# GPS layer on one core: edge sums in aligned runs of 32 nodes with a ones column per head, sixteen column-tiled products per block, the logit table in SBUF, and a rows stage on groups of seven tiles

## The chip, the cores and the metric

The kernel runs on one core of a Trainium2 chip. The metric is the device time of one execution in microseconds (us). TensorE is called PE, VectorE DVE, ScalarE ACT, GpSimd POOL and SyncE SP, as the profile does.

## The reference

A graph layer on 6250 nodes of 256 features and 206250 edges, sorted by destination. With xn the layer norm of x, it adds x, a graph attention over the edges, and a linear attention over the nodes; then a mixture of 8 experts, two for each node, is applied to the normed sum and added. The change touches the graph attention:

```python
h = einsum('nd,hdf->nhf', xn, W)                      # 4 heads of 64
e = leaky_relu(a_src[src] + a_dst[dst], 0.2)          # one logit per edge and head
alpha = softmax of e over the edges of one dst
out[dst] += h[src] * alpha                            # segment sum, then + bias
x = x + out + mix(xn);  x = x + experts(layernorm(x))
```

The kernel sums exp-weighted rows and the weights themselves for each node and divides afterwards.

## The kernel before

There are four stages with a barrier between them.

The node stage (line 175 on) normalizes the 49 tiles of 128 nodes, multiplies them by W and the q, k, v weights, and writes a row of each node to a table in DRAM (`node_table`: 256 features and 4 source logits, 1040 bytes). POOL clears `acc`, the SBUF accumulator, at L299 and L301; the second, of 128x12544, lies over the x tiles and so waits until `base_rows` is written. After the loop DVE works through the global maximum of the logits (L496 to L517), writes the destination logits as `dst_table` to DRAM (SP, L279 and L281), and goes on with the keys of the linear attention.

The edge stage (line 572 on) runs over 403 blocks of 512 edges (4 sub-blocks of 128). Three slots rotate. For block n:

- POOL issues four indirect gathers (L735), each of 128 rows of `node_table`. The gathers of block n wait until the products of block n-3 are done (`block_ps`) and until ACT has copied the indices (L749).
- SP loads the 32 rows of `dst_table` that begin at the block's first destination (L674).
- DVE makes a 0/1 mask of each edge against 32 destinations (L853) and a block-diagonal copy of the logit window (L856). PE transposes the mask (L800), ACT copies it back (L757), PE multiplies (L802): the destination logits of each edge.
- DVE adds and leaks the logits (L862 to L864), ACT takes exp (L763), DVE multiplies mask and exp in four instructions of 128x128 (L869) and sums them over the sub-blocks (L877).
- PE multiplies the gathered rows by the weights, eight products of 128x128x128 (L811; each float32 product is two passes in the trace), and the summed weights by ones (L815).
- DVE adds the result to `acc` in two instructions, two blocks later (L886). The window starts at an arbitrary node, so it is a byte address with a run-time offset.

After the loop a count of edges outside their window is read (L831, L992); a slow path (`any_order_stage`) runs if it isn't zero, and is skipped here.

The rows stage (line 1142 on) works on seven groups of seven tiles. `acc` holds features in partitions, so ACT copies each tile into four planes (L1308), PE transposes them (L1375), POOL scales the node's own row (L1263), and DVE joins them in pairs of tiles (L1458 to L1480). SP loads own row and base row of each tile (L1219, L1220). For each group, DVE then takes the moments (L555 to L560), ACT the square root (L1330), and DVE scale and shift (L1493, L1494). With that, ACT norms the seven tiles (L1316), PE transposes them (L1383), ACT copies them back (L1324) and PE computes the router logits (L1392). DVE routes (L1508 to L1539, with a count on PE, L1400), and POOL scatters the normed rows to the experts' lists, 14 indirect DMAs for each group (L1270), and waits until they have landed. DVE's order in the loop is: join group g, moments g, route g-1, scales g; at the end it is join 6, moments 6, scales 6, route 5, route 6.

The expert stage (line 1581 on) runs 56 tiles of 256 rows.

## Time and profile before

| | |
|---|---|
| time, median of 3 runs | 2994.07 us (2990.21 to 2996.14) |
| the profiled execution | 2993.34 us, span 2991.6 us |
| node stage | 0 to 218.5 us |
| edge stage | 218.5 to 2271.6 us |
| rows stage | 2274.6 to 2521.1 us (last scatter issued) |
| expert stage | 2535.2 to 2991.6 us |
| busy shares of the span | PE 73%, DVE 68%, POOL 63%, ACT 23% |
| mean granted TensorE clock | 0.803 of full |

The stages have different limits, so a share over the span says little; each stage is read by itself.

### The profile page before, as it was taken

How to read it: one execution, taken by the hardware profiler on the slowest of the kernel's cores; microseconds unless marked ns; L12 is line 12 of the kernel's file. 1: busy time of each engine (PE TensorE's matmuls, PEld its weight loads, DVE VectorE, ACT ScalarE, POOL GpSimd, SP SyncE). 2: the span in 40 equal slices, each digit the busy share in tenths (PEclk: the TensorE clock that was granted, in tenths of full speed). 3: DMA queues.
4: the chain of work that ended last, by engine and by line, in shares of the span. 5: the costliest groups of instructions: out<-in, count | busy, mean ns of one | idle time of the engine just before them, and what ended most of it. 6: DMA issues, size and time to landing. Idle time of an engine off the chain costs nothing. (4 is left out here: it accounts for less than half of the span.)

```text
span 2991.6 us, 53929 instructions
## 1 busy us (share of the span) xinstructions
PE 2193.3 (73%) x11750; PEld 1898.7 (63%) x11750; DVE 2049.2 (68%) x6681; ACT 689.5 (23%) x1961; POOL 1870.9 (63%) x1895
## 2 busy tenths in 40 slices
PE   4947777777777777777777777777774662999995
PEld 2736666666666666666666666666663551888884
DVE  6767888888888777777777777777775772333331
ACT  2421111111111122222222122222223771222221
POOL 0017777777777777777777777777773564344442
PEclk9977888888888768778787778778876555999997
DMA  5314444444444444444444444444445543788886
GB/s 166 110 31 109 115 116 115 115 116 115 115 115 116 114 129 131 133 131 133 132 132 132 132 122 106 106 107 107 107 107 137 157 147 111 205 214 218 217 213 179
DMA packets 302032, 397.24 MB, mean 133 GB/s; under 512 B 107248, under 2 KB 232436, under 8 KB 301736
## 3 DMA queue, kind: packets, MB, share of 16 engines
q0 software_dynamic: 98592, 242.29, 32.0%
q1 hardware_dynamic: 194688, 152.02, 17.0%
q10 hardware_dynamic: 8712, 2.53, 0.4%
q14 instruction: 31, 0.25, 0.0%
q8 instruction: 9, 0.15, 0.0%
HBM read 332.45 MB, written 70.62 MB: 135 GB/s over the span
## 5 line engine op out<-in xcount | busy, mean ns | idle before, releaser
L735 POOL DMA_INDIRECT region<-node_table,region x1612 | 1547.1, 960 | 495.3 <-issue 420.6
L811 PE MATMUL ps_p<-region 128*128 128x128 f32 x6448 | 1103.9, 342 | 0.0
L811 PEld LDWEIGHTS ps_p<-region 128*128 128x128 f32 x6448 | 1023.4, 249 | 0.0
L877 DVE TENSOR_REDUCE region<-region 128x128 f32<-128x512 f32 x403 | 419.6, 1041 | 12.6
L800 PE MATMUL ps_s<-ident,region 128*128 128x128 f32 x404 | 141.2, 350 | 384.6 <-DVE region L856 382.1
L763 ACT ACTIVATE region<-region 128x16 f32<-128x16 f32 x403 | 86.9, 216 | 1309.8 <-DVE region L864 1309.8
L800 PEld LDWEIGHTS ps_s<-ident,region 128*128 128x128 f32 x404 | 62.3, 154 | 472.0 <-DVE region L856 470.5
L869 DVE TENSOR_TENSOR region<-region 128x128 f32<-128x128 f32 x1612 | 359.4, 284 | 0.0
L1650 POOL DMA_INDIRECT sum_rows<-region,rows_of x112 | 174.7, 1560 | 270.1 <-DVE region L1749 245.3
L886 DVE TENSOR_TENSOR acc<-acc,ps_p 64x128 f32 x806 | 309.4, 384 | 47.0 <-issue 14.6
L802 PE MATMUL ps_s<-region 128*128 128x32 f32 x808 | 182.8, 311 | 148.0 <-ACT region L757 146.6
L802 PEld LDWEIGHTS ps_s<-region 128*128 128x128 f32 x808 | 135.9, 211 | 239.8 <-ACT region L757 237.2
L862 DVE TENSOR_TENSOR region<-region,ps_s 128x16 f32<-128x16 f32 x403 | 69.1, 172 | 296.6 <-DMA region<-node_table,region 278.0
L1747 DVE TENSOR_TENSOR region<-ps_ey,region 128x512 f32<-128x512 f32 x56 | 38.7, 692 | 243.5 <-PE ps_ey L1703 221.7
L1691 PE MATMUL ps_eu<-region 128*128 128x256 f32 x896 | 203.7, 381 | 0.0
L1703 PE MATMUL ps_ey<-region 128*128 128x256 f32 x896 | 202.4, 379 | 0.0
L815 PE MATMUL ps_p<-region,ones 128*128 128x128 f32 x806 | 200.5, 339 | 0.0
L757 ACT ACTIVATE region<-ps_s 128x128 f32<-128x128 f32 x404 | 111.9, 277 | 342.9 <-PE ps_s L800 342.9
L1703 PEld LDWEIGHTS ps_ey<-region 128*128 128x128 f32 x896 | 170.4, 190 | 23.0
L1691 PEld LDWEIGHTS ps_eu<-region 128*128 128x128 f32 x896 | 166.9, 191 | 20.5
L815 PEld LDWEIGHTS ps_p<-region,ones 128*128 128x128 f32 x806 | 162.1, 249 | 4.5 <-DVE region L877 1.9
L1664 ACT ACTIVATE region<-ps_eu,b1s 128x256 f32<-128x256 f32 x224 | 92.9, 471 | 259.9 <-PE ps_eu L1691 259.8
(252 smaller groups left out, 2212.2 us busy)
## 6 DMA issues: line engine op xcount, KB each, us to landing
region<-in_W_dram SPq DMA_DIRECT2D x112, 512.0 KB, 4.5
region<-node_table,region POOLq DMA_INDIRECT x1612
xe<-expert_in SPq DMA_DIRECT2D x56, 258.0 KB, 4.0
region<-dst_table SPq DMA_DIRECT2D x404, 4.0 KB
node_table<-acc SPq DMA_DIRECT2D x49, 130.0 KB, 2.0
acc<-in_x_dram SPq DMA_DIRECT2D x7, 896.0 KB, 15.6
base_rows<-acc SPq DMA_DIRECT2D x49, 128.0 KB, 1.7
mixed_rows<-o_row SPq DMA_DIRECT2D x49, 128.0 KB
```

The costliest lines, as they stand in the source:

```text
L735: pool.indirect_dma_start(out=rows[:, s, j, :], out_offset=None, in_=table[:, :], in_offset=bass.IndirectOffsetOnAxis(ap=idx[:, s * SUB + ...
L757: act.activation(maskT[:, s, :], ps_s[s][:, 0:P], ACT.Copy).then_inc(maskT_ready, 1)
L800: pe.transpose(ps_s[s][:, 0:P], mask[:, s].rearrange("p j w -> p (j w)"), ident[:, :]).then_inc(maskT_ps, 1)
L802: pe.matmul(ps_s[s][:, P:P + SUB * 8], maskT[:, s, :], dblk[:, s].rearrange("p j c -> p (j c)"), start=True, stop=True).then_inc(dlog_ps, 1)
L811: pe.matmul(ps_p[s][:, y * P:(y + 1) * P], rows[:, s, j, y * P:(y + 1) * P], wts[:, s, j, :], start=j == 0, stop=j == SUB - 1)
L815: pe.matmul(strided(ps_p[s], 2 * P, 192), ones[:, :], wsum[:, s].rearrange("p (a b) -> p a b", a=2), start=True, stop=True).then_inc(block ...
L869: m = dve.tensor_tensor(wts[:, s, j, :].rearrange("p (h w) -> p h w", h=G_HEADS), bcast(mask[:, s, j, :], 1, G_HEADS), bcast(ex[:, s, j, : ...
L877: dve.tensor_reduce(wsum[:, s, :], wts[:, s].rearrange("p j c -> p c j"), AX.X, ALU.add).then_inc(wsum_ready, 1)
L886: m = dve.tensor_tensor(a, a, quads(ps_p[s], half), ALU.add)
L1650: pool.indirect_dma_start(out=sum_rows[:, :], out_offset=bass.IndirectOffsetOnAxis(ap=rows_of[:, s % MS, b:b + 1], axis=0), in_=ye[:, s % ...
L1691: m = pe.matmul(ps_u[2 * (s % 2) + f // 2][:, (f % 2) * MT:(f % 2 + 1) * MT], w1s[:, s % WS, c, f * P:(f + 1) * P], xeT[:, s % 2, c, :], s ...
L1703: m = pe.matmul(ps_y[s % 2][:, b * DIM:(b + 1) * DIM], hidT[:, s % 2, c, b * P:(b + 1) * P], w2s[:, s % WS, c, :], start=c == 0, stop=c == ...
```

## The change

The accumulator now has the nodes in partitions: one run of 32 aligned nodes is a column of 65 values (64 features and a one, `HC`) in each head's 32 partitions. The table's row gets a ones column per head: 4*65 + 4 = 264 values, 1056 bytes, so the sum of weights comes out of the same product and both L877 and L815 go. A block's window of 32 destinations now may cross two aligned runs; `here` says for each partition which run it belongs to, and the window's destination logits and its sums are each done in two halves, scaled by `here[0]` and `here[1]`. The logit windows for all runs are built once in SBUF (`dblk`, at the end of the node stage: four matmuls and four DVE products of 128x1568), and `dst_table`, its two writes and the 404 loads of the edge loop go. PE and DVE read the run's number from SBUF into a register in each block.

```diff
-ROW = DIM + G_HEADS
+HC = F_HEAD + 1
+ROW = G_HEADS * HC + G_HEADS
 # node stage, POOL and ACT
-            pool.memzero(acc[:, used[0]:]).then_inc(consts, 1)
-            pool.wait_ge(base_out, 16 * TILES)
-            pool.memzero(acc[:, 0:TILES * DIM]).then_inc(consts, 1)
+            pool.memset(hrow[:, :, 0:G_HEADS * HC], 1.0).then_inc(consts, 1)
-                act.activation(hrow[:, s, :], ps_h[s][:, 0:DIM + 8], ACT.Copy, scale=un_scale[:, at(n)]).then_inc(h_ready, 1)
+                act.activation(hrow[:, s, 0:G_HEADS * HC].rearrange("p (h f) -> p h f", f=HC)[:, :, 0:F_HEAD],
+                               ps_h[s][:, 0:DIM].rearrange("p (h f) -> p h f", f=F_HEAD), ACT.Copy, scale=un_scale[:, at(n)])
+                act.activation(hrow[:, s, G_HEADS * HC:], ps_h[s][:, DIM:DIM + 8], ACT.Copy,
+                               scale=un_scale[:, at(n)]).then_inc(h_ready, 1)
 # node stage, DVE after L517 (PE makes ps_q with four matmuls spread x drow, each 128x392)
-            own.do(dve.memset(tmp[:, 0:8], 0.0))
+            own.do(dve.memset(dblk[:, ACC_C - 1, :], 0.0))
+            own.do(dve.tensor_copy(spread..., bcast(ident...)))
+            for c4 in range(SUB):
+                dve.wait_ge(drow_ps, c4 + 1)
+                own.do(dve.tensor_tensor(dblk[:, c4:ACC_C - 1:SUB, :]..., bcast(ps_q[c4 % 2][:, 0:TILES * 8]..., 2, SUB),
+                    bcast(bm, 1, TILES), ALU.mult))
+                dve.sem_inc(drow_ready, 1)
 # edge stage, ACT
-            act.memzero(acc[:, TILES * DIM:g["node_used"][0]]).then_inc(zeroed_a, 1)
+            act.memzero(acc[:, 0:ACC_C * HC]).then_inc(zeroed, 1)
+            act.wait_ge(here_ready, 1)
-                act.activation(maskT[:, s, :], ps_s[s][:, 0:P], ACT.Copy).then_inc(maskT_ready, 1)
+                for k in range(2):
+                    m = act.activation(maskT[:, s, k, :], ps_s[s][:, 0:P], ACT.Copy, scale=here[:, k, at(n)])
+                m.then_inc(maskT_ready, 1)
 # edge stage, PE
+                c = pe.value_load(column[0:1, at(n)], min_val=0, max_val=ACC_C - 2)
-                pe.matmul(ps_s[s][:, P:P + SUB * 8], maskT[:, s, :], dblk[:, s].rearrange("p j c -> p (j c)"), ...)
+                for k in range(2):
+                    m = pe.matmul(ps_s[s][:, 2 * P:2 * P + SUB * 8], maskT[:, s, k, :], dblk[:, bass.ds(c + k, 1), :].squeeze(1),
+                                  start=k == 0, stop=k == 1)
-                for y in range(2):
-                    for j in range(SUB):
-                        pe.matmul(ps_p[s][:, y * P:(y + 1) * P], rows[:, s, j, y * P:(y + 1) * P], wts[:, s, j, :], ...)
-                pe.wait_ge(wsum_ready, n + 1)
-                pe.matmul(strided(ps_p[s], 2 * P, 192), ones[:, :], wsum[:, s]..., ...).then_inc(block_ps, 1)
+                for j in range(SUB):
+                    for h in range(G_HEADS):
+                        m = pe.matmul(ps_p[s][h * WIN:(h + 1) * WIN, 0:HC], wts[:, s, j, h, :],
+                                      rows[:, s, j, h * HC:(h + 1) * HC], start=j == 0, stop=j == SUB - 1)
+                m.then_inc(block_ps, 1)
 # edge stage, DVE: before the loop column, offset, dst & 31, dif, here; in the loop
-                (mask) (dblk window) (four products of 128x128) (TENSOR_REDUCE into wsum)
+                (mask) dve.tensor_tensor(wts[:, s], bcast(mask[:, s], 2, G_HEADS), bcast(ex[:, s], 3, WIN), ALU.mult)
-                for half in range(2): tensor_tensor(a, a, quads(ps_p[s], half), ALU.add)
+                for k in range(2):
+                    a = acc3[:, bass.ds(c + k, 1), :].squeeze(1)
+                    m = dve.scalar_tensor_tensor(out=a, in0=ps_p[s][:, 0:HC], scalar=here[:, k, at(n)], in1=a,
+                                                 op0=ALU.mult, op1=ALU.add)
```

In the rows stage the sums go through DRAM to come to one node per partition: SP writes them to `agg_rows`, in four DMAs for each group whose runs are 65 values, 260 bytes, and loads them back with the own rows and the base rows, three DMAs of seven tiles each. The planes on ACT, their transposes on PE and the scaling on POOL go; DVE joins seven tiles in five instructions. The buffers of the loads are double.

```diff
+            def to_rows(gr):
+                for h in range(G_HEADS):
+                    sp.dma_start(agg_rows[at(gr, GT * P), h * HC:(h + 1) * HC].rearrange("(c w) f -> w c f", w=WIN),
+                                 acc3[h * WIN:(h + 1) * WIN, at(gr, GT * SUB), :]).then_inc(agg_out[gr % 2], 16)
+            def load(gr, s):
+                sp.wait_ge(agg_out[s], slot_count(gr, s, 64, 2))
+                if not isinstance(gr, int) or gr >= 2:
+                    sp.wait_ge(x1_ready, gr - 1)
+                    sp.wait_ge(x1_out, gr * 16 - 16)
+                    sp.wait_ge(n_ready, gr * GT - GT)
+                (three dma_start: h_in, a_in, x1 of seven tiles).then_inc(row_in[s], 16)
+            def store(gr, s):
+                sp.wait_ge(x1_ready, gr + 1)
+                sp.dma_start(rows_of(sum_rows, gr), x1[:, s]).then_inc(x1_out, 16)
+            to_rows(0)
+            to_rows(1)
+            for gr in range(2):
+                load(gr, gr)
+                to_rows(gr + 2)
+            for gr in range(GROUPS):
+                store(gr, gr % 2)
+                if gr + 2 < GROUPS:
+                    load(gr + 2, gr % 2)
+                if gr + 4 < GROUPS:
+                    to_rows(gr + 4)
 # rows stage, DVE
+            def attended(gr, s):
+                dve.wait_ge(row_in[s], slot_count(gr, s, 48, 2))
+                own.do(dve.tensor_tensor(num, num, w, ALU.mult))                     # 7*4*65
+                own.do(dve.tensor_tensor(h_in[:, s], h_in[:, s], a_in[:, s], ALU.add))
+                own.do(dve.reciprocal(rl[:, :, :], num[:, :, :, F_HEAD]))
+                own.do(dve.tensor_tensor(num..., num..., bcast(rl[:, :, :], 3, F_HEAD), ALU.mult))  # 7*4*64
+                own.do(dve.tensor_tensor(base, num[:, :, :, 0:F_HEAD], base, ALU.add))
+                dve.sem_inc(x1_ready, 1)
+                (seven bn_stats)
```

## Rows read from the trace of the kernel before

**Rows 1.** The page's busy tenths of POOL, in 40 slices of the span.

```profile
POOL 0017777777777777777777777777773564344442
```

**Rows 2.** L735 on POOL in stretches of 200 us: stretch, busy, count, clock, DMA share, GB/s.

```profile
260.00:460.00 200.00, 151.78 (x159) 0.82 0.43 115
...
2060.00:2260.00 200.00, 151.66 (x159) 0.79 0.41 107
```

**Rows 3.** L735 by its line (min/median/max), then grouped: count, busy, mean | idle, releasers.

```profile
L735 POOL DMA_INDIRECT region<-node_table,region x1612: 947/953/1680, 220.9 to 2261.4; - x180
...
L735 POOL DMA_INDIRECT region<-node_table,region x1612 | 1547.1, 960 | 495.3 <-issue 420.6 <-PE ps_p L815 58.8 <-ACT region L749 15.9
```

**Rows 4.** Groups of instructions by line, 150 to 2350 us, as in Rows 3.

```profile
L811 PE MATMUL ps_p<-region 128*128 128x128 f32 x6448 | 1103.9, 342 | 0.0
L877 DVE TENSOR_REDUCE region<-region 128x128 f32<-128x512 f32 x403 | 419.6, 1041 | 12.6
L800 PE MATMUL ps_s<-ident,region 128*128 128x128 f32 x404 | 141.2, 350 | 384.6 <-DVE region L856 382.1
```

**Rows 5.** Order of time, end of the node stage: start, duration, engine, line.

```profile
165.59 10.55 POOL L301 MEMSET acc<- 128x12544 uint32 x1 [157.95 <-DMA base_rows<-acc]
...
166.63 9.52 DVE L503 TENSOR_SCALAR tmp<-ident,kcol 4x4 f32<-4x4 f32 x1
```

**Rows 6.** Order of time, start of the edge stage.

```profile
222.90 1.71 PE L796 MATMUL ps_b<-region,ones 1*128 1x403 f32 x2 [4.88 <-DVEq L842]
...
223.46 1.00 DVE L846 CAST region<-dst_raw 128x1612 f32<-128x1612 int32 x1
...
224.72 1.83 DVE L850 TENSOR_TENSOR region<-region,ps_b 128x1612 f32<-128x1612 f32 x1 [0.27 <-PE ps_b L796]
...
226.59 0.29 DVE L853 TENSOR_TENSOR region<-region 128x128 f32<-128x128 f32 x1
...
231.11 3.76 PE L811 MATMUL ps_p<-region 128*128 128x128 f32 x16
...
235.70 0.95 POOL L735 DMA_INDIRECT region<-node_table,region  x1 [0.30 <-issue]
...
236.28 2.03 PE L811 MATMUL ps_p<-region 128*128 128x128 f32 x16
```

**Rows 7.** Order of time, end of the edge stage.

```profile
2270.84 0.19 PE L831 MATMUL ps_b<-ones,region 128*1 128x1 f32 x2 [1.00 <-DVEq L990]
```

**Rows 8.** DMA issues by tile: count, KB each, median us from issue to landing.

```profile
acc<-in_x_dram SPq DMA_DIRECT2D x7, 896.0 KB, 15.6
...
expert_in<-pad_rows SPq DMA_DIRECT2D x2, 1032.0 KB, 9.7
...
dst_table<-drow SPq DMA_DIRECT2D x1, 196.0 KB, 6.1
```

**Rows 9.** Order of time, rows stage: first own row, scales, a route.

```profile
2289.83 4.75 POOL L1263 TENSOR_TENSOR h_in<-h_in,w_self 128x256 f32<-128x256 f32 x7 [13.93 <-DMA b_in<-base_rows]
...
2306.76 0.17 DVE L1494 SCALAR_TENSOR_TENSOR shift<-mv,scale 128x7 f32<-128x7 f32 x1
...
2329.30 0.22 DVE L1508 TENSOR_TENSOR lg<-ps_rl,brow 128x56 f32<-128x56 f32 x1 [0.15 <-DVE mv L560]
...
2338.70 0.17 DVE L1494 SCALAR_TENSOR_TENSOR shift<-mv,scale  x1
...
2452.92 0.17 DVE L1494 SCALAR_TENSOR_TENSOR shift<-mv,scale 128x7 f32<-128x7 f32 x1
```

**Rows 10.** Order of time, last group: first norms, route, first scatter.

```profile
2476.99 1.52 ACT L1316 ACTIVATE region<-acc,shift,scale 128x512 f32<-128x512 f32 x2
...
2488.53 0.22 DVE L1508 TENSOR_TENSOR lg<-ps_rl,brow 128x56 f32<-128x56 f32 x1 [7.32 <-PE ps_rl L1392]
...
2502.51 0.95 POOL L1270 DMA_INDIRECT expert_in<-region,place  x1 [2.98 <-DMA expert_in<-region,place]
```

**Rows 11.** Order of time, start of the program: seven bn_stats.

```profile
27.34 2.39 DVE L431 BATCH_NORM_STATS2 st<-acc 128x6 f32<-128x256 f32 x7 [1.67 <-DMA acc<-in_x_dram]
```

More of the change, by code:

```diff
@@ L39 @@
 WIN = 32
+ACC_C = N_PAD // WIN + 1
 ACC_W = N_PAD + WIN
+DBLK_AT = ACC_W * 4 - ACC_C * WIN
 WINDOWS = -(-N_NODES // WIN)
@@ L618, in edge_stage @@
     win = carve(WIN)
-    bm = carve(SUB * 8).rearrange("p (j c) -> p j c", j=SUB)
-    bases = carve(BLOCKS + 1, dt=I32)
-    bases_f = carve(BLOCKS)
+    here = carve(2 * BLOCKS).rearrange("p (k b) -> p k b", k=2)
+    bases = carve(BLOCKS, dt=I32)
+    column = carve(BLOCKS + 1, dt=I32)
+    offset = carve(BLOCKS, dt=I32)
+    bases_f = carve(2 * BLOCKS).rearrange("p (k b) -> p k b", k=2)
+    part_i = carve(1, dt=I32)
+    part = carve(1)
     badn = carve(2)
@@ L667, in _ @@
                          allow_slow_non_contiguous=True).then_inc(dst_in, 16)
-            sp.wait_ge(dst_in, 32)
-            sp.wait_ge(pool_consts, 2)
-            def body(n, s):
-                base = sp.value_load(bases[0:1, at(n)], min_val=0, max_val=N_PAD)
-                sp.wait_ge(mask_ready, n + 1)
-                sp.dma_start(dwin[:, s, :], bcast(dst_table[bass.ds(base, WIN), :], 0, SUB)).then_inc(dwin_in[s], 16)
-            def run(first, count, extra):
-                rounds(sp, Own(sp, None), first, count, SL, 0, body, extra, (0,) * SL)
             def mixed_out(n):
@@ L763, in body @@
                 act.activation(ex[:, s], lg[:, s], ACT.Exp).then_inc(ex_ready, 1)
-                mask_copy(n + 1, (s + 1) % SL)
+                if not last:
+                    mask_copy(n + 1, (s + 1) % SL)
             def query_exp(t):
@@ new lines, in _ @@
+            own.step(dve.tensor_copy(win, win_i))
+            own.do(dve.tensor_scalar(part_i, part_i, WIN - 1, None, ALU.bitwise_and))
+            own.step(dve.tensor_copy(part, part_i))
+            low = dif.bitcast(I32)
+            r0 = rel[:, 0:BLOCKS * SUB]
+            own.do(dve.tensor_scalar(low, dst_raw[:, 0:BLOCKS * SUB], WIN - 1, None, ALU.bitwise_and))
+            own.do(dve.tensor_copy(r0, low))
+            own.do(dve.tensor_copy(dif, dst_raw[:, 0:BLOCKS * SUB]))
+            own.step(dve.scalar_tensor_tensor(out=r0, in0=dif, scalar=-float(N_NODES), in1=r0, op0=ALU.add, op1=ALU.max))
@@ L852, in prepare @@
+            dve.wait_ge(bases_ps, 1)
+            own.do(dve.tensor_scalar(here[:, 0, :], ps_o[:, 0:BLOCKS], part[:, 0:1], None, ALU.is_le))
+            own.do(dve.tensor_scalar(here[:, 1, :], here[:, 0, :], -1.0, 1.0, ALU.mult, ALU.add))
+            dve.sem_inc(here_ready, 2)
+            d3 = dif.rearrange("p (b j) -> p b j", j=SUB)
+            own.do(dve.tensor_tensor(d3, d3, bcast(ps_b[:, 0:BLOCKS], 2, SUB), ALU.subtract))
             def prepare(n, s):
-                own.do(dve.tensor_tensor(mask[:, s], bcast(rel[:, bass.ds(n * SUB, SUB)], 2, WIN), bcast(win, 1, SUB),
-                                         ALU.is_equal))
@@ L881, in accumulate, with body @@
                 dve.wait_ge(block_done, n + SL)
[L882 to L887 removed]
+                c = dve.value_load(column[0:1, at(n)], min_val=0, max_val=ACC_C - 2)
+                for k in range(2):
+                    a = acc3[:, bass.ds(c + k, 1), :].squeeze(1)
+                    m = dve.scalar_tensor_tensor(out=a, in0=ps_p[s][:, 0:HC], scalar=here[:, k, at(n)], in1=a,
+                                                 op0=ALU.mult, op1=ALU.add)
+                    if k == 0:
                         own.step(m)
                 m.then_inc(block_done, 1)
[L891 removed]
+            def body(n, s, last=False):
                 logits(n, s)
[L893 removed]
+                if not last:
+                    prepare(n + 1, (s + 1) % SL)
                 weigh(n, s)
@@ L998, in any_order_stage @@
     e = g["edge_buffers"]
-    acc, ident, ones, spans = (g[k] for k in ("acc", "ident", "ones", "spans"))
-    table, dst_table = g["table"], g["dst_table"]
-    src_idx, idx, dst_raw, rel, rows, mask, maskT, dwin, dblk, wts, wsum, lg, ex, z, lr, win, bm = (e[k] for k in (
-        "src_idx", "idx", "dst_raw", "rel", "rows", "mask", "maskT", "dwin", "dblk", "wts", "wsum", "lg", "ex",
-        "z", "lr", "win", "bm"))
-    acc4 = acc[:, :].rearrange("p (w c) -> p w c", c=4)
+    acc, ident, ones, spans, dblk = (g[k] for k in ("acc", "ident", "ones", "spans", "dblk"))
+    table = g["table"]
+    acc3, src_idx, idx, dst_raw, rel, rows, mask, maskT, wts, lg, ex, z, lr, win = (e[k] for k in (
+        "acc3", "src_idx", "idx", "dst_raw", "rel", "rows", "mask", "maskT", "wts", "lg", "ex", "z", "lr", "win"))
     with ExitStack() as ctx:
@@ L1347, in body @@
                 gates(gr - 1)
-            for j in range(GT):
-                gather_planes(j, j % 2)
             deviation(0)
@@ L1365, in _ @@
         def _(pe):
-            pe.sem_inc(planes_ps, 2)
-            def sums(gr, s, j):
-                n, s = gr * GT + j, (s + j) % 2
-                pe.wait_ge(planes_ready, n + 1)
-                pe.wait_ge(x1_ready, n + 1 + GT - (4 if j > 3 else 7 if j == 3 else 3))
-                for c in range(4):
-                    m = pe.transpose(ps_t[j % 4][:, c * P:(c + 1) * P], planes[:, s, c, :], ident[:, :])
-                m.then_inc(planes_ps, 1)
             def rows_across(gr, s, j):
@@ L1412, in body @@
                 count(gr - 1)
-            for j in range(GT):
-                sums(0, 0, j)
             pe.wait_ge(loads, 64)
```

384 lines of the change are left out of this document (135 added, 249 removed).

## The prediction

> **What bounds the kernel now.** I read first the page's slices of POOL: seven tenths busy through the whole edge stage, two thirds of the span, with hardly a dent [rows 1]. A share of 70% looks like slack, so the next view is the gathers in stretches of 200 us: 159 in the first and 159 in the last, 151.8 and 151.7 us busy [rows 2], although the DMA share goes from 0.43 to 0.41 and up to 0.49 between, and DVE and PE carry the linear attention in some stretches and not in others. A rate that nothing else moves is POOL's own. The gathers by line say what the other 30% are: 1612 gathers at a median 953 ns, and of 495 us idle before them 420.6 are "issue", for which nothing shown is to blame; PE accounts for 58.8, ACT for 15.9 [rows 3]. One gather so costs 0.953 + 0.304 = 1.257 us, a block 5.03, and 1612 of them 2027 us; from the first gather to the end of the last there are about 2042. So the edge stage is POOL bound from end to end, and the other engines matter there only until their period passes 5.03 us, or at its two ends.
>
> **What the change does, part by part.**
>
> *Middle of the edge stage: 0.* It keeps 1612 gathers of 128 rows. What it removes is beside them: L877 (403 x 1.041 = 420 us of DVE) and part of L811 (6448 passes, 1103.9 us of PE) [rows 4], L815, three of four instructions of L869, the 404 loads of `dst_table`. None ends POOL's idle time for more than 58.8 us in 2042 [rows 3]. From below, the whole excess of the stage over 1612 x 1.257 could go, about 12 us; from above, rows of 1056 instead of 1040 bytes could cost 1.5% of the 1547 busy us, 24. I take 0: the time did not follow the DMA share [rows 2].
>
> *PE in a block.* The 16 passes and the sums become 32 passes with 32 weight columns and 65 moving ones, and no row shows such a pass. From above stand the passes of 128: 2.03 us for 16 at the faster clock, 127 ns each [rows 6]; at the slower one 3.76, 235 ns. From below a product of one column: 0.19 us for two passes, 95 ns [rows 7], an upper reading itself, since they waited for each other. I take 87 ns at the clock of these stretches (0.77 to 0.83, between the two levels), 32 x 87 = 2.8 us. Mask transpose, ACT's two copies instead of one, and the products of the two halves are some 1.9 by L800 (350 ns a pass) [rows 4]; 4.7 us in all fit in 5.03, thinly. In the kernel before, L800 waits 382 us for DVE [rows 4], 0.95 us a block, so PE is not far from its limit there either.
>
> By the Trainium skill's "TensorEngine Tiling (Array Packing)", Key Properties, column tiles run loads and products in parallel, which would make the 32 passes shorter than mine. It also says that changing the tiling mode drains the engine, which speaks against the change twice in each block. No row here shows either; the second is the rule beside rival C.
>
> *Node stage: 0.* DVE's 4x4 instruction takes 9.52 us [rows 5], for the clearing at L301, 10.55 us on POOL, runs beside it and blocks it; the clearing goes, so -9.4. In the same DVE chain come a copy (0.4), a product on PE like L796 (1.71) and four DVE products of 1568 values, 1.78 each by 1.83 for 1612 [rows 6]: 0.4 + 1.7 + 7.1 = 9.2, with gaps 9.5. The second ACT instruction of each tile (0.3 us) is hidden under PE in a tile; without that cover it is 13 us. Writing `dst_table` (6.1 us [rows 8]) was beside the keys of the linear attention. Net +0.1.
>
> *Start of the edge stage: +4.5.* DVE makes one cast (1.00) and one subtraction (1.83) over 1612 values before the first mask at 226.59 [rows 6]. Now come an AND and a cast more (1.0 each, up to 1.8), a maximum (1.83), two passes over 403 values and a second base product: about 6.2, bounds 4.7 to 8, so the first mask is at 232.8. From the first mask to the end of the first products is 226.59 to 234.87 = 8.3 us, so POOL may start its thirteenth gather at 241.1 + 0.3; in the kernel before it went 1.26 after the twelfth's 235.70 [rows 6], at 236.95. The difference is 4.5. The added waits for `here` on ACT and PE end before that. ACT's clearing of `acc` lies in the same 14 us. At the end of the stage L877 falls out of the last block's chain: -1.0 [rows 4]. Edge stage: +3.5, bounds 2 to 8.
>
> *Rows stage: -11.* Before, scale and shift of group 0 are ready at 2306.9 and of group 5 at 2453.1, 29.2 us a group [rows 9]; the last scatter is sent at 2521.05, 68 us later. After, four quantities set it.
> First, the rate of large transfers: of seven loads of x, 896 KB each, the median lands 15.6 us after issue [rows 8], so about four in 15.6, the first one's latency among it: 3.4 to 3.9 each, I take 3.6.
> Second, the fill. SP's queue holds two pads (2 x 1032 KB, 8.3 us by this rate; 9.7 to landing [rows 8]), then `to_rows` of two groups in runs of 260 bytes (3.6 each by bytes; I take 1.5 times, 5.4, up to 2 times), then group 0's three loads (10.8 + 2 to land). From 2274.6: 8.3 + 10.8 + 12.8 + 1 gives 2307.5, 18 us after the first own row of before was used (2289.83) [rows 9].
> Third, DVE's work on a group: two multiplications of 1820 and 1792 values and two additions of 1792, 2.03 to 2.07 by L850 [rows 6], a reciprocal (0.35), seven bn_stats (2.39 [rows 11]), moments 1.4: 12.4, with gaps 13.0. Scale and shift add 0.9, so group 0 is ready at 2321.5: +15, bounds +10 to +25.
> Fourth, the period P. DVE does join, moments, route, scales; route and scales are 2329.30 to 2338.9 = 9.6 [rows 9]. A load of group g+1 waits on SP for the norms of group g-1, 9.0 us after its scales (route 11.5 after the first norm [rows 10], less about 2.5 for the last tile's transpose, copy and logits); behind that waiting load stand the next `to_rows` and the store. It lands L = 16.5 later (3 x 3.6 + 2, and 3.7 for the scatters of the group before, which run beside it; 12.8 to 22), which is A = L - P + 9.0 after the scales of g. So P = A + 13.0 + 9.6, and P = (L + 31.6)/2 = 24.0; with L's bounds 22.2 to 27. The norm chain (11.8) is below A + 13.0 = 14.5. All transfers of a group, by bytes: `to_rows` 5.4, loads 10.8, store 3.6, 14 scatters of some 132 KB 7.4, together 27.2, so in the three periods that still hold a `to_rows` the transfers leave no gap, and the store (sent while a load runs) pushes the next load back; I add 2 in each of two and 1 in one. Five periods: 120 + 5 = 125. The tail from group 5's scales: A + 13 + 0.95 + 8.6 = 24 until route 5 is done, 14 sends (14 x 1.257 = 17.6), 3 waiting for them to land [rows 10], and 18.5 for the last: 63. The last send is at 2321.5 + 125 + 63 = 2509.5, so -11.5; I take -11, with the bounds of fill and period -27 to +14. Planes on ACT, their transposes and POOL's scaling are off this chain.
>
> *Sum*, on the profiled execution's 2993.34 (0.73 below the median): -11 + 3.5 + 0.1 = 2985.9. Expert stage unchanged.
>
> **The rivals.**
>
> *A, the forecast:* 2986, its own range 2968 to 2999.
>
> *B, the short runs cost more than I gave them.* At 2.5 times its bytes a `to_rows` takes 9 us; the fill grows by 2 x 3.6 = 7, and the transfers of a group to 31 in the three periods that hold one (27.2 in the others, which then bind as well): 3 x 31 + 2 x 27.2 = 147 instead of 125. That is +29 on the forecast, less some 9 that the lighter periods catch up: 3006. For it: a write of 6272 runs of 32 bytes took 6.1 us though it is only 196 KB [rows 8], more than the 3.6 of a load of 896 KB. Against: these runs are eight times as long. The Trainium skill's "DMA: Bandwidth & Descriptors", Specifications, puts the least size for full rate at 512 bytes, with a read-modify-write below. By that rule this rival holds; the row with 32-byte runs agrees only in direction.
>
> *C, PE becomes the bound of a block: slower.* It decides from a pass of 98 ns ((5.03 - 1.9)/32). A drain and refill twice a block, about 0.2 each by the short product [rows 7], makes 5.1 us: 0.07 x 403 = +28, about 3014; at 127 ns a pass 6.0 us, +390 and about 3376. For it: only 0.95 us of slack a block before [rows 4], and twice as many passes. Against: they are half as wide.
>
> *D, the change does not bring what it says:* a fill of +20 and a period of 25.5 in the rows stage eat the shorter chain (20 - 18.5 - 5 = -3.5), the edge stage pays 3.5, and the sum is 0: 2991 to 2998, about 2994.
>
> **How the numbers follow.** A 48%, D 22%, B 16%, C 14%. The prediction is A's, 2986. Some 0.2%, 6 us, is what a measurement can tell from no change: faster is the part of A below 2988 (the more likely part, for its low bounds reach further) and a little of the middle's gain in case D, 47%; same 25% (most of D, A's top); slower 28% (B, C, the rest). The range leaves out C's heavy half and A's fringe: from 2966, where the gathers' 12 us are recovered too, to 3014, where B or C's light case ends.
>
> **What would show it.** Right: 159 gathers in each 200 us again; PE idle in every block; the first gathers stalling 4 to 5 us at the thirteenth; first scales of the rows stage near 2324 (3 us later than 2321.5, as the edge stage is) and then 24 to 26 us apart. Wrong: the gathers' idle time put down to PE (C), or a gather whose median is not 953 ns, since 10 ns of it are 16 us; group 0 landing after 2318 or loads 20 us long (B); a period that follows the route and not the load.

## The result, and the profile after

The changed kernel takes 3099.8 us (median of 8 runs, 3095.4 to 3105.0) against 2992.8 for the kernel before: 1.0357 times as long, 95% interval 1.0346 to 1.0368. The prediction was 2986, with a range from 2966 to 3014 and a chance of 0.28 for slower.

By stages, from the two profiled executions (spans 2991.6 and 3094.0): POOL's clearing of the spare rows, the first thing that it does in the rows stage, starts at 2274.56 before and at 2358.98 after, so node and edge stage together are 84.4 longer. From there to the end of the last scatter it is 246.5 before (2521.05) and 264.4 after (2623.40): 17.9 longer. What follows is equal (470.5 and 470.6). 84.4 + 17.9 is the whole difference. The clearing and the last scatter of the kernel before, and the clearing after (start, duration; the last scatter after is shown below):

```profile
2274.56 0.53 POOL L1247 MEMSET pad_rows<- 128x516 f32 x1 [12.18 <-POOLq L1006]
...
2519.50 1.55 POOL L1270 DMA_INDIRECT expert_in<-region,place  x1 [0.30 <-issue]
```

```profile
2358.98 0.53 POOL L1233 MEMSET pad_rows<- 128x516 f32 x1 [12.22 <-POOLq L1011]
```

First the page after: POOL's slices, TensorE's clock and the DMA engines, in 40 slices of the span.

```profile
POOL 0017777777777777777777777777772266244443
PEclk9965555555555555555555555555555555899998
DMA  5303444444444444444444443333337994688887
```

POOL looks as in [rows 1], only two slices longer. The granted clock is 0.50 through the edge stage, the lower of its two levels, where it was 0.77 to 0.83, and DMA is over 0.9 in two slices of the rows stage. The gathers in stretches of 200 us (stretch, busy, count, clock, DMA share, GB/s), as in [rows 2]:

```profile
260.00:460.00 200.00, 152.65 (x156) 0.50 0.42 113
...
2060.00:2260.00 200.00, 154.09 (x151) 0.50 0.38 102
```

156 in the first and 151 in the last, where it was 159 in both. POOL is as busy as before or more, so it isn't waiting longer: each gather is longer. The line by itself and the group, as in [rows 3]:

```profile
L730 POOL DMA_INDIRECT region<-node_table,region x1612: 948/953/2362, 219.6 to 2345.8; - x180
```

```profile
L730 POOL DMA_INDIRECT region<-node_table,region x1612 | 1633.8, 1014 | 494.4 <-issue 428.5 <-PE ps_p L819 64.6 <-ACT region L744 1.0
```

The idle time is 494.4 for 495.3, of which PE ends 64.6 for 58.8. Busy is 1633.8 for 1547.1: +86.7, the whole of the edge stage's loss. The median is still 953 ns, so a few gathers must be much longer. Of the 1612 instructions in the order of time, 199 take over 1.2 us (6 before), nearly all 1.38 to 1.47; 192 of them are the third gather of a block; the excess over 0.953, with durations to 0.01 us, adds up to 95.5 us (8.9 before). One of them, and one that isn't slow, in the order of time (start, duration):

```profile
1507.04 0.95 POOL L730 DMA_INDIRECT region<-node_table,region  x1 [0.30 <-issue]
1507.05 0.71 DVE L883 TENSOR_TENSOR region<-region 128x512 f32<-128x512 f32 x1
...
1512.00 0.69 DVE L883 TENSOR_TENSOR region<-region 128x512 f32<-128x512 f32 x1
...
1512.07 1.45 POOL L730 DMA_INDIRECT region<-node_table,region  x1 [0.30 <-issue]
```

L883 is the multiply of mask and exp, now one instruction of 128x512. Where it begins 0.01 us after the gather, the gather takes 0.95; where it begins 0.07 us ahead, 1.45. Of the 199 slow gathers 193 begin while L883 runs, most of them 0.04 to 0.15 us after it began, and these all end about 0.83 us after L883 does: -0.07 + 0.69 + 0.83 = 1.45.

PE had room, contrary to the third rival. The products of a block in the order of time:

```profile
1509.46 1.10 PE L819 MATMUL ps_p<-region 128*32 128x65 f32 x32
```

32 passes in 1.10 us are 34 ns each at the lower clock. What the experiments turn on is the group of L883, 403 times 703 ns:

```profile
L883 DVE TENSOR_TENSOR region<-region 128x512 f32<-128x512 f32 x403 | 283.4, 703 | 11.0 <-ACT region L762 0.9
```

The start of the edge stage and of the rows stage (SP's queue, DVE, and the last scatter), in the order of time:

```profile
231.76 0.29 DVE L870 TENSOR_TENSOR region<-region 128x128 f32<-128x128 f32 x1
...
239.80 0.95 POOL L730 DMA_INDIRECT region<-node_table,region  x1 [2.70 <-PE ps_p L819]
...
2362.01 20.35 SPq L1195 DMA_DIRECT2D agg_rows<-acc  x8
...
2401.95 2.06 DVE L1397 TENSOR_TENSOR acc<-acc,w_self 128x1820 f32<-128x1820 f32 x1 [39.85 <-DMA acc<-base_rows]
...
2415.00 0.17 DVE L1414 SCALAR_TENSOR_TENSOR shift<-mv,scale 128x7 f32<-128x7 f32 x1
...
2447.73 0.17 DVE L1414 SCALAR_TENSOR_TENSOR shift<-mv,scale  x1
...
2558.78 0.17 DVE L1414 SCALAR_TENSOR_TENSOR shift<-mv,scale 128x7 f32<-128x7 f32 x1
...
2621.85 1.55 POOL L1249 DMA_INDIRECT expert_in<-region,place  x1 [0.31 <-issue]
```

The first mask is at 231.76 and the thirteenth gather at 239.80, after 2.70 of waiting for PE. SP needs 20.35 us to put out the eight DMAs of `to_rows` for two groups, with the spare rows' two transfers still ahead of them in its queue; the first group's rows are joined from 2401.95, after 39.85 of waiting for DMA, and the scales of groups 0, 1 and 5 are ready at 2415.2, 2447.9 and 2559.0: 56 us after the stage's start where it was 32, then 28.8 us a group.

### The profile page after: what moved, and what is told of

Same layout as the page of the kernel before. It is cut to its first block and busy times, and to the rows that moved or that the text cites. A ratio compares the mean times of both kernels' runs of the same rounds, so it can differ in the third digit from the quotient of the medians.

```text
span 3094.0 us, 62910 instructions
## 1 busy us (share of the span) xinstructions
PE 1748.3 (57%) x18009; PEld 1355.2 (44%) x18010; DVE 1397.9 (45%) x4468; ACT 786.9 (25%) x2362; POOL 1928.6 (62%) x1845
## 5 line engine op out<-in xcount | busy, mean ns | idle before, releaser
L730 POOL DMA_INDIRECT region<-node_table,region x1612 | 1633.8, 1014 | 494.4 <-issue 428.5
L808 PE MATMUL ps_s<-acc,region 128*128 x1612 | 425.8, 405 | 370.6 <-ACT region L755 370.6
L808 PEld LDWEIGHTS ps_s<-acc,region 128*128 128x128 f32 x1612 | 373.6, 322 | 487.0 <-issue 487.0
L877 DVE TENSOR_TENSOR region<-region,ps_s 128x16 f32<-128x16 f32 x403 | 69.0, 171 | 987.5 <-DMA region<-node_table,region 981.2
L819 PE MATMUL ps_p<-region 128*32 128x65 f32 x12896 | 442.0, 315 | 1.8 <-DVE region L883 1.8
L819 PEld LDWEIGHTS ps_p<-region 128*32 128x32 f32 x12896 | 344.7, 167 | 28.0 <-DVE region L883 2.1
L755 ACT ACTIVATE region<-ps_s,region 128x128 f32<-128x128 f32 x806 | 252.5, 364 | 274.2 <-PE ps_s L805 274.1
L883 DVE TENSOR_TENSOR region<-region 128x512 f32<-128x512 f32 x403 | 283.4, 703 | 11.0 <-ACT region L762 0.9
L891 DVE SCALAR_TENSOR_TENSOR acc<-ps_p,region,acc 128x65 f32 x806 | 211.8, 285 | 127.1 <-issue 123.6
L1249 POOL DMA_INDIRECT expert_in<-region,place x98 | 116.3, 1187 | 146.8 <-DVEq L1461 103.5
L1667 DVE TENSOR_TENSOR region<-ps_ey,region 128x512 f32<-128x512 f32 x56 | 38.7, 692 | 243.1 <-PE ps_ey L1623 208.5
L870 DVE TENSOR_TENSOR region<-region 128x128 f32<-128x128 f32 x403 | 117.7, 292 | 0.0
```

The source lines that it names most:

```text
L730: pool.indirect_dma_start(out=rows[:, s, j, :], out_offset=None, in_=table[:, :], in_offset=bass.IndirectOffsetOnAxis(ap=idx[:, s * SUB + ...
L755: m = act.activation(maskT[:, s, k, :], ps_s[s][:, 0:P], ACT.Copy, scale=here[:, k, at(n)])
L808: m = pe.matmul(ps_s[s][:, 2 * P:2 * P + SUB * 8], maskT[:, s, k, :], dblk[:, bass.ds(c + k, 1), :].squeeze(1), start=k == 0, stop=k == 1)
L819: m = pe.matmul(ps_p[s][h * WIN:(h + 1) * WIN, 0:HC], wts[:, s, j, h, :], rows[:, s, j, h * HC:(h + 1) * HC], start=j == 0, stop=j == SUB - 1)
L870: dve.tensor_tensor(mask[:, s], bcast(rel[:, bass.ds(n * SUB, SUB)], 2, WIN), bcast(win, 1, SUB), ALU.is_equal).then_inc(mask_ready, 1)
L883: dve.tensor_tensor(wts[:, s], bcast(mask[:, s], 2, G_HEADS), bcast(ex[:, s], 3, WIN), ALU.mult).then_inc(w_ready, 1)
```

## The experiments

Three theories for the gathers: S, a DVE instruction that reads two inputs from SBUF keeps out a gather that begins while it runs; L, its length alone counts, or the new order of the block; W, the wider rows. For the rows stage: R, the 260-byte runs cost time for each run; B, the bytes through DRAM and back do. (The letters are the experiments' own: rival B of the prediction is on R's side.)

**The exp in PSUM.** L883 keeps its length and place, but reads one input from PSUM.

```diff
-act.activation(ex[:, s], lg[:, s], ACT.Exp)
+act.activation(ps_s[s][:, 3*P : 3*P + 16], lg[:, s], ACT.Exp)
-dve.tensor_tensor(wts[:, s], bcast(mask[:, s], 2, G_HEADS), bcast(ex[:, s], 3, WIN), ALU.mult)
+dve.tensor_tensor(wts[:, s], bcast(mask[:, s], 2, G_HEADS), bcast(ps_s[s][...], 3, WIN), ALU.mult)
```

> The changed kernel with one edit: ACT writes the exp weights of a block to PSUM instead of SBUF, so that DVE's multiply of 128x512 has one input in SBUF and one in PSUM; its length stays about 0.7 us and its place in the order too. In the changed kernel 199 of 1612 gathers take 1.4 to 1.5 us instead of 0.953, 193 of them begin 0.04 to 0.15 us after that multiply did, and the excess over 0.953 adds up to 95.5 us. Theory S (a DVE instruction that reads two inputs from SBUF shuts out a gather that begins while it runs): the slow gathers go, excess below 12 us, and the kernel takes 3099.8 - 86 = about 3014 us (3006 to 3022). Theory L (the length of the DVE instruction is what matters, whatever it reads): no change, 3100. Theory W (rows of 1056 instead of 1040 bytes): no change, 3100.

Measured: 3007.0 us, 1.0042 of the kernel before (1.0026 to 1.0059). The gathers' group, the multiply's group, and two instructions in the order of time:

```profile
L733 POOL DMA_INDIRECT region<-node_table,region x1612 | 1541.6, 956 | 494.4 <-issue 375.2 <-PE ps_p L822 117.9 <-ACT region L747 1.0
L886 DVE TENSOR_TENSOR region<-region,ps_s 128x512 f32<-128x512 f32 x403 | 277.3, 688 | 1.9 <-ACT ps_s L765 0.9
```

```profile
304.34 0.69 DVE L886 TENSOR_TENSOR region<-region,ps_s 128x512 f32<-128x512 f32 x1
...
304.48 0.95 POOL L733 DMA_INDIRECT region<-node_table,region  x1 [0.30 <-issue]
```

The multiply begins 0.14 us ahead of the gather, the worst place in the changed kernel, and the gather takes 0.95. Of 360 blocks in the middle 233 have it 0.02 to 0.35 ahead of the third gather (213 in the changed kernel), yet 7 gathers in all are slow. It is not the length, not the instant alone and not the row's width: a second input in SBUF is what it takes. The 1056-byte rows cost nothing: 956 ns a gather for 960.

**Four multiplies.** The changed kernel with four of 128x128, as before.

```diff
-dve.tensor_tensor(wts[:, s], bcast(mask[:, s], 2, G_HEADS), bcast(ex[:, s], 3, WIN), ALU.mult)
+for j in range(SUB):
+    dve.tensor_tensor(wts[:, s, j], bcast(mask[:, s, j], 1, G_HEADS), bcast(ex[:, s, j], 2, WIN), ALU.mult)
```

> The changed kernel with one edit: the multiply of 128x512 is four of 128x128 again (0.28 us each, both inputs in SBUF). Theory S: a gather that begins within the first of them waits for that one alone and gets in before the second, so the excess falls from 95.5 to below 25 us: 3015 to 3035 us. If DVE keeps the gather out over all four, it stays at 3095 to 3130. Theory W: 3100.

Measured: 3018.1 us, 1.0079 (1.0062 to 1.0096); the gathers' group:

```profile
L730 POOL DMA_INDIRECT region<-node_table,region x1612 | 1554.5, 964 | 494.2 <-issue 417.2 <-PE ps_p L819 75.6 <-ACT region L744 1.3
```

Excess 16.2; 144 gathers take over 1.0 us, but only 10 over 1.1: a gather waits for one short multiply at most and gets in before the next.

**The multiply later.** The sums of block n-2 are added ahead of the multiply.

```diff
 logits(n, s); prepare(n + 1, ...)
-weigh(n, s)
 accumulate(n - 2, ...)
+weigh(n, s)
```

> The changed kernel with one edit: in each block DVE adds the sums of block n-2 (two instructions, 0.5 us) before the 128x512 multiply instead of after it. Nothing in the multiply changes but its time: it begins 0.5 us later, about 0.4 to 0.6 us after the third gather of a block began, and ends at about 1.2, just before the next one begins at 1.257. Theory S, which says that only the instant at which a gather begins counts: the slow gathers go, excess below 20 us, about 3014 to 3025 us. Theory L and theory W: no change, 3100.

Measured: 3130.0 us, 1.0456 (1.0438 to 1.0473): the expectation failed, and not by the mechanism. In the order of time:

```profile
1500.79 0.95 POOL L730 DMA_INDIRECT region<-node_table,region  x1 [0.30 <-issue]
...
1501.40 0.53 DVE L891 SCALAR_TENSOR_TENSOR acc<-ps_p,region,acc 128x65 f32 x2 [0.68 <-issue]
...
1501.84 0.68 DVE L883 TENSOR_TENSOR region<-region 128x512 f32<-128x512 f32 x1
...
1502.05 1.30 POOL L730 DMA_INDIRECT region<-node_table,region  x1 [0.30 <-issue]
```

L891 stands idle 0.68 us before it begins ("issue", reading the run's number), which I had left out, so the multiply moved 1.2 us and not 0.5: from 0.04 ahead of the third gather (median) to 0.12 ahead of the fourth, which is 1.257 later. 286 of 292 slow gathers are now fourth ones. The rule for the duration holds here too: -0.21 + 0.68 + 0.83 = 1.30.

**One multiply in the kernel before.**

```diff
-for j in range(SUB):
-    dve.tensor_tensor(wts[:, s, j, :]..., bcast(mask[:, s, j, :], 1, G_HEADS), bcast(ex[:, s, j, :], 2, WIN), ALU.mult)
+dve.tensor_tensor(wts[:, s]..., bcast(mask[:, s], 2, G_HEADS), bcast(ex[:, s], 3, WIN), ALU.mult)
```

> The kernel before with one edit: its four multiplies of 128x128 (L869) become one of 128x512 (0.7 us), both inputs in SBUF. In the kernel before the first of them begins 0.0 to 0.5 us after the third gather of a block did (0.2 in most blocks), since the product that makes the logit window comes ahead of it. Theory S: the instruction begins after the gather and ends before the next, so few gathers are slow: 2990 to 3003 us. Theory L: as many slow gathers as in the changed kernel, 2993 + 80 = about 3070.

Measured: 2994.3 us, 0.9999 (0.9989 to 1.0009), gathers:

```profile
L735 POOL DMA_INDIRECT region<-node_table,region x1612 | 1547.0, 960 | 495.2 <-issue 418.1 <-PE ps_p L815 60.0 <-ACT region L749 17.1
```

The same instruction with the same inputs costs nothing here, for it begins 0.22 us after the third gather (median; 8 of 360 are in the bad place, and the few gathers that begin while it runs are slow here too). So merging the four was not enough by itself: the change also took the logit window's product (L856) out of the block, which stood between the mask and the multiply, and the multiply came 0.27 us forward, from +0.23 (median, four multiplies) to -0.04. A third gather and what DVE did then, in the kernel before:

```profile
1501.10 0.95 POOL L735 DMA_INDIRECT region<-node_table,region  x1 [0.30 <-issue]
1501.13 0.19 DVE L856 TENSOR_TENSOR region<-region 128x32 f32<-128x32 f32 x1 [0.20 <-DVE region L853]
1501.25 0.88 DVE L869 TENSOR_TENSOR region<-region 128x128 f32<-128x128 f32 x4
```

**The multiply early, in the kernel with one multiply.**

```diff
-prepare(n + 1, ...)
 weigh(n, s)
+prepare(n + 1, ...)
```

> The kernel of e4_before_one_mult (2994.3), with DVE's 128x512 multiply put ahead of the next block's mask and logit window, as soon as the exp is there. It then begins about 0.3 us earlier in the block, -0.1 us by the start of the third gather where it stood at +0.2. Nothing else of the change is in it: rows of 1040 bytes, the old products, sums and rows stage. Theory S: that instant is the one at which the changed kernel lost its time, so slow gathers of 1.2 to 1.5 us appear in a good part of the blocks, excess 50 to 110 us: 3035 to 3100 us. If something else of the change makes the gathers slow: 2990 to 3000.

Measured: 3134.1 us, 1.0466 (1.0448 to 1.0483), above the range that S gave, and this tells less than it seems to. The gathers' line by stretches of 200 us, and its group:

```profile
460.00:660.00 200.00, 133.74 (x140) 0.78 0.38 102
...
1860.00:2060.00 200.00, 149.15 (x148) 0.74 0.39 103
```

```profile
L735 POOL DMA_INDIRECT region<-node_table,region x1611 | 1578.3, 980 | 603.1 <-issue 456.9 <-PE ps_p L815 130.0 <-ACT region L749 16.2
```

Slow gathers rose from 16 to 83 and the excess from 8.8 to 41 us, as S has it, mostly in the late stretches (149.15 us busy for 148 gathers). But 140 gathers in an early stretch, 133.74 us busy, are few because POOL waits: idle 603.1, of which PE ended 130.0 (60.0 with the old order). The next block's mask now comes later, and PE with it. That is the larger part of the loss, and it is not S.

**A useless instruction ahead of the multiply.** The changed kernel, and nothing moved or taken away.

```diff
+dve.tensor_tensor(wts[:, s, 0], ps_s[s][:, 0:P], mask[:, s], ALU.mult)   # overwritten by the next
 dve.tensor_tensor(wts[:, s], bcast(mask[:, s], 2, G_HEADS), bcast(ex[:, s], 3, WIN), ALU.mult)
```

> The changed kernel with one instruction more in each block: ahead of the 128x512 multiply DVE makes a useless product of 128x128 (0.29 us, one input in PSUM) whose result the multiply overwrites. The multiply keeps its length and its two inputs in SBUF, but begins 0.3 us later by the start of the third gather: in the changed kernel 213 of 360 blocks have it begin 0.02 to 0.35 us ahead of that gather (middle value -0.04), here it should stand near +0.25, as in the kernel before (+0.23). Theory S: the slow gathers go although DVE has 403 instructions and 117 us more to do: 3012 to 3025 us. Theory L, or that the new order of the block is at fault and not the instant: 3095 to 3130 us.

Measured: 3013.8 us, 1.0064 (1.0047 to 1.0081). Gathers, and a block in the order of time:

```profile
L730 POOL DMA_INDIRECT region<-node_table,region x1612 | 1548.1, 960 | 494.1 <-issue 384.6 <-PE ps_p L819 108.5 <-ACT region L744 1.0
```

```profile
1502.36 0.29 DVE L883 TENSOR_TENSOR region<-ps_s,region 128x128 f32<-128x128 f32 x1
...
1502.52 0.95 POOL L730 DMA_INDIRECT region<-node_table,region  x1 [0.30 <-issue]
...
1502.68 0.69 DVE L885 TENSOR_TENSOR region<-region 128x512 f32<-128x512 f32 x1
```

The multiply (L885 here) stands 0.16 after the gather (median +0.29, none of 360 in the bad place), and 86 us come back by adding work. That the instant decides is shown.

**The rows stage.** Four kernels on top of the first experiment, then two that combine them. The table is read from the scale rows and the last scatter as above: from the stage's start to the first scales, five periods, from the sixth group's scales to the end of the last scatter, and the whole. The stages are those of one profiled execution each. The kernel before took 2993.7 us beside the first experiment, 2990.3 beside the next four and 2995.1 beside the last two, so times from two of these sets are uncertain against each other by some 5 us.

| kernel | to first scales | five periods | rest | stage | time, us (median) |
|---|---|---|---|---|---|
| before | 32.2 | 146.2 | 68.1 | 246.5 | 2992.8 |
| changed | 56.0 | 143.8 | 64.6 | 264.4 | 3099.8 |
| exp in PSUM | 57.9 | 144.5 | 64.7 | 267.1 | 3007.0 |
| long runs both ways | 37.8 | 124.0 | 66.2 | 228.0 | 2966.8 |
| short runs on the read | 45.1 | 130.3 | 68.5 | 243.9 | 2985.3 |
| SBUF to SBUF | 38.1 | 127.6 | 70.7 | 236.4 | 2975.8 |
| spare rows last | 43.0 | 131.6 | 68.5 | 243.1 | 2986.1 |
| SBUF to SBUF, spare rows last | 32.5 | 127.6 | 74.4 | 234.5 | 2971.7 |
| the same, fetched early | 31.3 | 122.9 | 68.7 | 222.9 | 2963.4 |

*Long runs both ways*: `agg_rows` holds each partition's 28 runs side by side.

```diff
-for h in range(G_HEADS):
-    sp.dma_start(agg_rows[at(gr, GT * P), h * HC:(h + 1) * HC]...("(c w) f -> w c f"), acc3[h * WIN:(h + 1) * WIN, ...])
+sp.dma_start(agg_rows[at(gr, P), :], acc3[:, at(gr, GT * SUB), :])
```

> The kernel of e1_exp_in_psum (3007.0 us, rows stage 267.1 us from POOL's first clearing to the end of the last send, 20.6 more than the kernel before), and in its rows stage the sums go to DRAM and back in whole rows of a partition, 7280 bytes each, the same bytes in as many stages. This leaves out the rearrangement from runs in partitions to one node per partition, so it shows the price of the 260-byte runs alone. Theory R (the time is that of the short runs: two groups' writes take 20 us where their bytes would take 7): the fill shrinks by 13 and each of the next periods by some 3 to 6, together 20 to 30: 2977 to 2987 us. Theory B (it is the bytes that go through DRAM and back, whatever their runs): no more than 5 less, 3002 to 3008 us.

2966.8 us, 0.9921 (0.9904 to 0.9937): 40 less than with short runs (39 by the stage), more than expected. The kernel leaves out the rearrangement to one node per partition. The same bytes go the same way, so theory B falls. The price of the 260-byte runs is some 40 us of this stage: 20 in the fill, 20 in five periods. A group's write is also one DMA in place of four here, and the runs of its read are longer; but in the changed kernel it is not the number of DMAs that holds up the write, for the DMA engines are busy all through it. Twelve us of the fill there and here, first the engines' busy times, at the end the clock, the DMA share (over 1 where an engine's packets overlap) and GB/s:

```profile
2372.00:2384.00 12.00, 0.00 (x0) 0.00 (x0) 0.00 (x0) 0.00 (x0) 0.00 (x0) 0.50 1.36 89
```

```profile
2276.00:2288.00 12.00, 0.00 (x0) 0.00 (x0) 0.00 (x0) 0.00 (x0) 0.00 (x0) 0.50 1.02 341
```

At 89 GB/s the 910 KB of a group take 10.5 us.

*Short runs on the read*: written as above, read back in 16 DMAs of 32 partitions by 7 runs a group.

> The kernel of e1_exp_in_psum, with the short runs on the other side: the sums are written to DRAM in whole rows of 7280 bytes and read back in 260-byte runs, 16 DMAs a group. The number of short runs is the same. If a short run costs time wherever it is, 3003 to 3015 us (16 issues a group on SP, some 8 us, come on top); if only a short write to DRAM costs, 2985 to 2995 us.

2985.3, 0.9982 (0.9972 to 0.9991): 22 less, as expected if only a short write to DRAM costs. The 18 that it stays behind long runs both ways are the short reads, or the 16 issues a group on SP; the two were not separated, but the trace speaks for the issues: while SP puts out the first group's 16 reads (11.17 us), the DMA engines are half idle.

```profile
2293.00:2300.00 7.00, 0.00 (x0) 0.00 (x0) 0.00 (x0) 0.00 (x0) 0.00 (x0) 0.50 0.50 96
```

*SBUF to SBUF*: the same 16 DMAs, straight from `acc`.

```diff
-sp.dma_start(a_in[:, s], rows_of(agg_rows, gr))
+for c in range(SUB):
+    for h in range(G_HEADS):
+        sp.dma_start(a_in[c * WIN:(c + 1) * WIN, s, :, h * HC:(h + 1) * HC], acc3[h * WIN:(h + 1) * WIN, ...][:, :, c, :])
```

> The kernel of e1_exp_in_psum, with the sums copied from SBUF to SBUF, 16 DMAs of 260-byte runs a group, without DRAM between: half the bytes and half the transfers for the sums, the same number of short runs, and a group no longer waits for the group after it. Theory R with a cost for each run wherever it goes: the fill loses one group's write (10 us) and the load of the sums (3), the periods what the load of the sums took: 2985 to 2997 us. If a short run between two places in SBUF is cheap: 2965 to 2985 us. If 16 issues a group bind SP: 3007 or more.

2975.8, 0.9951 (0.9934 to 0.9968): 31 less, in the range of the second expectation. A short run between two places in SBUF costs little enough, and 16 issues a group do not cost what the third expectation (3007 or more) gave them.

*Spare rows last.*

> The kernel of e1_exp_in_psum, with the two transfers of 1032 KB that fill the spare rows of the experts' lists moved from the head of SP's queue to behind the last group's store, when the DMA engines are half idle. If the fill's transfers follow one another and the rest of the rows stage starts with them, all of the 8 us that those two take come off: 2997 to 3001 us. If the end is set by something that does not wait for the first group's rows: 3005 to 3008 us.

The two transfers to the spare rows go behind the last store. 2986.1, 0.9984 (0.9974 to 0.9993): 21 less, below both expectations, where their bytes account for 8. SP's queue with those two transfers at its head (exp in PSUM) and without them:

```profile
2271.70 21.28 SPq L1198 DMA_DIRECT2D agg_rows<-acc  x8
```

```profile
2267.14 12.04 SPq L1194 DMA_DIRECT2D agg_rows<-acc  x8
```

The eight DMAs of `to_rows` hold SP for 21.28 us behind them and for 12.04 without. That is SP's queue and not the transfers: by the trace's records of the DMA packets the writes of the first two groups run from 2279.0 to 2302.1 behind them and from 2268.0 to 2288.1 without, so they begin 9.5 us sooner after the stage's start, near the 8 of the bytes, and are 3.0 shorter. The fill as a whole is 14.9 shorter. Why the later periods are shorter too (131.6 for 144.5) was not settled.

*SBUF to SBUF, spare rows last*, and then also the loads of own rows and sums moved ahead of the waits for the norms, which only the base rows need:

```diff
-    sp.wait_ge(x1_out, gr * 16 - 16); sp.wait_ge(n_ready, gr * GT - GT)
 (h_in, a_in)
+    sp.wait_ge(x1_out, gr * 16 - 16); sp.wait_ge(n_ready, gr * GT - GT)
 (x1)
```

> e7_direct (2975.8) with the two transfers to the spare rows behind the last store, as in e8_pads_last, which gained 21 us where the fill's transfers filled the DMA engines. Here the fill is shorter (scales of the first group 38.1 us after the stage's start, against 57.9), with about 8 us of it from those two transfers. If their bytes count: 2964 to 2970 us. If SP's 16 issues in a row (15 us in the first group) set the fill, and not the DMA engines: 2973 to 2977.

> e9_direct_pads_last, with the sums and the own rows of group g+2 fetched as soon as DVE has joined group g; only the load of the base rows waits for group g's norms, since only they still stand in its buffer. In e7_direct the first scales of successive groups are 23.2 to 28.1 us apart where DVE alone needs about 23, and the 16 issues of a group (11 us) begin only after the norms. If that wait sets the longer periods: five periods of 23 to 24, 8 to 14 us less than e9_direct_pads_last, 2952 to 2961 us. If the scatters' transfers set them: no change.

2971.7, 0.9921 (0.9905 to 0.9938), between its two expectations: 4 less than SBUF to SBUF by the times, 2 by the stage, whose fill is 5.6 shorter and whose rest is 3.7 longer. And 2963.4, 0.9896 (0.9880 to 0.9913), 8 less again, at the small end of what was expected of that wait (the range in time, to 2961, was missed), and 1% less than the kernel before. Of the last one:

```profile
2268.36 12.47 SPq L1201 DMA_DIRECT2D acc<-acc  x16
...
2286.16 2.06 DVE L1402 TENSOR_TENSOR acc<-acc,w_self 128x1820 f32<-128x1820 f32 x1 [15.15 <-DMA acc<-base_rows]
...
2299.22 0.17 DVE L1419 SCALAR_TENSOR_TENSOR shift<-mv,scale 128x7 f32<-128x7 f32 x1
...
2322.41 0.17 DVE L1419 SCALAR_TENSOR_TENSOR shift<-mv,scale  x1
...
2422.14 0.17 DVE L1419 SCALAR_TENSOR_TENSOR shift<-mv,scale 128x7 f32<-128x7 f32 x1
```

The 16 issues of the first group still take SP 12.47 us, to 2280.83, before DVE can join its rows at 2286.16. The first two periods are 23.2, what DVE needs for one group, the other three 24.3 to 26.5, where 23 to 24 was expected of all.

## Why the prediction was wrong, step by step

- *"Middle of the edge stage: 0"* is the step that failed: +86 us, all in the gathers' own time, none in what they wait for. I showed that no other engine ended POOL's idle time, and took DVE's 420 us for work that lies beside it. That holds for waits. It left out that an instruction can be stretched by another engine's without any wait, and the bound from above (24 us) was worked out from the row's width, which costs nothing. The rows that spoke of it were there. In [rows 5] DVE's 4x4 takes 9.52 us beside POOL's clearing, and I used it, in one direction only. In [rows 3] the longest gather takes 1680 ns. And the prediction counted L869's three instructions less as a pure gain.
- Forming one instruction of four, and taking L856 from the block, were both costed at nothing as removals off the path. Each alone does little harm (2994.3 for the first in the kernel before; four multiplies again, which leaves the second alone, gives 3018.1 with the new rows stage, and the useless product, which takes back its shift, 3013.8); together they put 0.7 us of DVE across the start of a gather in half of the blocks.
- *PE in a block*: 87 ns a pass was far too much; it is 34, at the lower clock. Rival C does not occur. The clock that fell to 0.50 costs nothing here: POOL's idle time is 494.4 us for 495.3.
- *Node stage +0.1*: POOL's first instruction of the edge stage is at 218.24 after, at 218.97 before: -0.7. Right.
- *Start of the edge stage +4.5*: the first mask came at 231.76 (forecast 232.8) and the thirteenth gather 2.9 us later than before (239.80 for 236.95), within its bounds. The -1.0 at the stage's end did not come: from the last gather to POOL's clearing it is 12.2 us in both.
- *Rows stage -11*: +17.9. The mechanism was rival B's, and nearly its size: 9 us a `to_rows` there, 20.35 for two here; five periods 147 there, 143.8 here. The fill was +23.8, just under its upper bound of +25, where B gives 15 + 7; the tail of 63 was 64.6. I took 1.5 times the bytes' time because the runs are eight times as long as those of `dst_table` [rows 8]; 2.5 to 3 was right (10.5 us at 89 GB/s, for 3.6). The order of SP's queue was read as the sum of its bytes; moving the two spare-row transfers was worth 21 and not 8.
- One reading was off without weight: from the first gather to the end of the last, 2042 us, there are 15 us over 1612 x 1.257, not 12.
- None of the rivals held the cause of the larger part, so chances and range were too narrow on the slow side for that reason and not because a term was mis-sized: without the slow gathers (exp in PSUM) the time is 3007.0, within the range.

## What to carry to other kernels

Where an engine's own time per instruction sets the pace, ask not only what it waits for but what else runs at the instant at which it begins; the sign is a median that stays while the mean moves. When DVE's instructions are merged beside a stream of gathers, give the long one an input in PSUM, or check where in the gathers' rhythm it will begin: a shift of 0.3 us was worth 86 us here. Runs of 260 bytes that are written to DRAM should be priced by the run, and transfers that nobody needs yet do not belong at the head of a queue.

## What the runs showed of the hardware

- A gather that begins while a DVE product of two SBUF inputs runs ends 0.83 us after that product, instead of 0.95 after its own start. The boundary lies 0.03 to 0.05 us after the product's start: a gather that begins earlier than that is not slowed, and the product gives way instead. In the changed kernel, begun 0.03 us ahead of the gather it takes 0.75 us, at the same instant 0.72, 0.02 behind it 0.70, and from 0.04 behind it 0.69 as always. At all distances between it ends as if it had begun 0.03 us after the gather. With one of the inputs in PSUM nothing happens (gathers 0.95 and products 0.69 at every distance). The Trainium skill's "SBUF — State Buffer", SBUF: two separate sides, says that DVE and GpSimd share a pair of ports that is locked for a whole instruction by the one that starts first, for DVE among others when it has two SBUF inputs and the GpSimd instruction reads SBUF. The runs agree on DVE's side; on POOL's they differ, since a product that begins during a gather's 0.95 us is held for its first 0.03 us and not for the rest of it; no run shows when in that time a gather reads SBUF.
- 32 passes with 32 weight columns and 65 moving ones take 1.10 us at the lower clock, 34 ns each, where 16 passes of 128 by 128 took 3.76, 235 ns each [rows 6], at the lower clock too.
- With 3584 runs of 260 bytes a group (910 KB) from SBUF to DRAM the DMA engines are busy all the time and move 89 GB/s; with long runs both ways they move 341. The short reads of 260 bytes left them half idle at 96 GB/s, with 16 issues a group on SP.
